# Two attentions, a projection and an expert routing: reordered products, an earlier start of the experts, fewer stores

### What is the reference?

```python
x = x + attention0(ln(x))   # 16 heads of 8; scores + gate(x) * position_bias; softmax; output projection
x = x + experts(ln(x))      # 16 experts: best 2 of 4 groups, then 4 experts; weights sum to 1; plus a shared expert
x = x + attention1(ln(x))   # 8 heads, q and k of 64, value of 128 per head; heads added up
x = x + fp4_ffn(ln(x))      # 352 hidden; inputs and weights rounded to 4 bits in blocks of 16

# routing
scores = sigmoid(x @ w_gate.T)                       # 4096 tokens x 16
group  = top2(scores.reshape(T, 4, 4)).sum(-1)       # keep the 2 best groups
w, idx = top4(scores where group kept);  w = w / (w.sum(-1) + 1e-6)
```

### What was edited?

The fill rows of the key table are stored by 6 transfers in place of 16. In the projection ScalarE writes the 16-bit high part itself, from PSUM, where VectorE cast it. In the first attention the sums of the item before are turned after the sixth tile (`OUT_STEP` 5) and divided in the seventh. Routing moves into the experts' block: only the first chunk is weighed and turned ahead of the first unit, the rest inside the first frame, in the place of the attention's buffer. In the second attention every unit from the fourth on carries the value product of three units before, and both halves of the sums are split behind the reads of tile 0.

```diff
@@ phase_weights, sync engine
-                    for b in range(B):
-                        tok = slice(b * N, (b + 1) * N)
-                        sp.dma_start(g.d_k[x, :, 3 * D0:3 * D0 + 2, tok], farw[:, x, 0:1, :].to_broadcast([H0, 2, N])).then_inc(tab_stored, 16)
-                        sp.dma_start(g.d_k[x, :, 3 * D0 + 2, tok], farw[:, x, 1, :]).then_inc(tab_stored, 16)
+                    for row, part in enumerate((0, 0, 1)):
+                        sp.dma_start(g.d_k[x, :, 3 * D0 + row, :].rearrange("h (b n) -> h b n", b=B),
+                                     farw[:, x, part:part + 1, :].to_broadcast([H0, B, N])).then_inc(tab_stored, 16)
@@ phase_project0, scalar engine
+            act.wait_ge(stored[u], 16 + (n - u) * (11 * 16 // 2))
             act.wait_ge(s.q_psum, done(n))
-            nc.scalar.activation(qk32[:, u, 0, :], ps[:, Q, :], ACT.Identity, bias=g.bqk[:, 0:1], scale=float(SCALE0)).then_inc(s.q_biased, 1)
+            nc.scalar.activation(qk32[:, u, 0, :], ps[:, Q, :], ACT.Identity, bias=g.bqk[:, 0:1], scale=float(SCALE0))
+            nc.scalar.activation(qk16[:, u, 0, 0, :], ps[:, Q, :], ACT.Identity, bias=g.bqk[:, 0:1], scale=float(SCALE0)).then_inc(s.q_biased, 1)
...
@@ phase_project0, vector engine
-                ins = nc.vector.tensor_copy(qk16[:, u, i, 0, :], qk32[:, u, i, :])
-            link(ins)
-            for i in range(2):
                 ins = nc.vector.tensor_tensor(qk16[:, u, i, 1, :], qk32[:, u, i, :], qk16[:, u, i, 0, :], ALU.subtract)
@@ phase_attend0
-    OUT_STEP, M_STEP = 2, 4
+    OUT_STEP, M_STEP = 5, 4
...
@@ route_parts (was phase_route), vector engine, behind the ranks
+        def weigh(t0, t1):
+            sl, k = sc[:, t0:t1, :], t1 - t0
+            link(v.tensor_tensor(sl, sl, rank[:, t0:t1, :], ALU.mult))
+            link(v.tensor_reduce(total[:, t0:t1], sl, AX.X, ALU.add))
...
+            v.tensor_tensor(parts[:, t0:t1, NE:2 * NE], sl, hi16[:, t0:t1, :], ALU.subtract).then_inc(r.ready, 1)
+
+        weigh(0, CT)
+        r.weigh_rest = lambda: weigh(CT, NT)
...
+    def turn_shares(pe, c):
+
+        pe.wait_ge(r.ready, 1 if c == 0 else 2)
+        pe.wait_ge(r.moved, 1 if c == 0 else 1 + c)
+        for k in range(CT):
+            ins = nc.tensor.transpose(ps[0:2 * NE, bank_of(c), k * P:(k + 1) * P], parts[:, c * CT + k, :], g.ident[:, :])
+        ins.then_inc(r.turned, 1)
...
@@ phase_experts, tensor engine
+        routing.turn_weights(pe)
         for f in range(2):
-            up(0, 0, f)
+            up(0, 0, f, True)
+        routing.turn_shares(pe, 0)
+        pe.wait_ge(routing.moved, 2)
+        pe.wait_ge(routing.cleared, 2)
+        for f in range(2):
+            nc.tensor.matmul(ps[:, COMB + f, :], g.expert[:, f, :], g.combT[:, 0:CHUNK], start=True, stop=True).then_inc(s.up_psum, 1)
...
+                if first and 2 <= f <= NC:
+                    routing.turn_shares(pe, f - 1)
@@ phase_experts, vector engine
+        routing.choose(dve)
         for f in range(2):
             unit(0, 0, f)
+        routing.weigh_rest()
@@ phase_attend1, tensor engine
-                    for behind in {4: (0,), 5: (1, 2), 6: (3,)}.get(unit, (unit - 3,) * (unit > 6)):
-                        values(h, b, *divmod(behind, 2))
+                    if unit >= 3:
+                        values(h, b, *divmod(unit - 3, 2))
@@ phase_attend1, vector engine
-                if t in (0, 1) and not first:
-                    split_y(*before, t)
+                if t == 0 and not first:
+                    for half in range(2):
+                        split_y(*before, half)
```

More of the change, by code:

```diff
@@ L210, in _ @@
                 for x in range(2):
-                    for b in range(B):
-                        tok = slice(b * N, (b + 1) * N)
-                        sp.dma_start(g.d_k[x, :, 3 * D0:3 * D0 + 2, tok], farw[:, x, 0:1, :].to_broadcast([H0, 2, N])).then_inc(tab_stored, 16)
-                        sp.dma_start(g.d_k[x, :, 3 * D0 + 2, tok], farw[:, x, 1, :]).then_inc(tab_stored, 16)
-                sp.wait_ge(tab_stored, 16 * (1 + 4 * B))
+                    for row, part in enumerate((0, 0, 1)):
+                        sp.dma_start(g.d_k[x, :, 3 * D0 + row, :].rearrange("h (b n) -> h b n", b=B),
+                                     farw[:, x, part:part + 1, :].to_broadcast([H0, B, N])).then_inc(tab_stored, 16)
+                sp.wait_ge(tab_stored, 16 * (1 + 6))
             @block.scalar
@@ L431, in phase_project0 @@
     stored = [sem(f"a_stored{u}") for u in range(2)]
-    LINKS = 4
+    LINKS = 3
     def store_k(sp, n, u):
@@ L501, in step @@
             act.wait_ge(s.qk_parts, done(n - 2))
+            act.wait_ge(stored[u], 16 + (n - u) * (11 * 16 // 2))
             act.wait_ge(s.q_psum, done(n))
-            nc.scalar.activation(qk32[:, u, 0, :], ps[:, Q, :], ACT.Identity, bias=g.bqk[:, 0:1], scale=float(SCALE0)).then_inc(s.q_biased, 1)
+            nc.scalar.activation(qk32[:, u, 0, :], ps[:, Q, :], ACT.Identity, bias=g.bqk[:, 0:1], scale=float(SCALE0))
+            nc.scalar.activation(qk16[:, u, 0, 0, :], ps[:, Q, :], ACT.Identity, bias=g.bqk[:, 0:1], scale=float(SCALE0)).then_inc(s.q_biased, 1)
             act.wait_ge(s.k_psum, done(n))
-            nc.scalar.activation(qk32[:, u, 1, :], ps[:, K, :], ACT.Identity, bias=g.bqk[:, 1:2]).then_inc(s.k_biased, 1)
+            nc.scalar.activation(qk32[:, u, 1, :], ps[:, K, :], ACT.Identity, bias=g.bqk[:, 1:2])
+            nc.scalar.activation(qk16[:, u, 1, 0, :], ps[:, K, :], ACT.Identity, bias=g.bqk[:, 1:2]).then_inc(s.k_biased, 1)
             if not last:
@@ L889, in bank_free @@
             if ring[at] == "o":
+                if isinstance(item, int) and item == 0:
+                    pe.wait_ge(s.m_moved, done(1))
                 pe.wait_ge(s.o_ready, done(item - 1))
@@ L1048, in item_steps @@
                     at = ring.index("o")
-                    bank_free(h, b, at)
+                    if left >= 1:
+                        bank_free(h, b, at)
                     turn_o(*before, at)
@@ L1304, in _ @@
                 pipeline(dve, [(2, add_stats), (3, normalise)])
[L1307 to L1376, removed]
-                    dve.wait_ge(summed, counts[1])
[L1378 to L1410, removed]
-                        nc.tensor.transpose(ps[:, W_BANKS[i], x:y], g.wgud[0:y - x, at:at + P], g.ident[0:y - x, 0:y - x])
-                for c, (x, y) in enumerate(FC):
-                    ins = nc.tensor.transpose(ps[0:y - x, W_BANKS[2], c * P:(c + 1) * P], g.wgud[:, UPS + x:UPS + y], g.ident[:, :])
-                ins.then_inc(w_turned, 1)
-                pe.wait_ge(ready, 1)
-                pe.wait_ge(w_moved, 1)
-                for c in range(NC):
-                    for k in range(CT):
-                        ins = nc.tensor.transpose(ps[0:2 * NE, c, k * P:(k + 1) * P], parts[:, c * CT + k, :], g.ident[:, :])
-                    ins.then_inc(turned, 1)
-            @block.scalar
-            def _(act):
-                act.wait_ge(w_turned, 1)
-                for i in range(2):
-                    nc.scalar.copy(g.wguT[:, i, :], ps[:, W_BANKS[i], 0:FI])
-                for c, (x, y) in enumerate(FC):
-                    ins = nc.scalar.copy(g.wdT[0:y - x, c, :], ps[0:y - x, W_BANKS[2], c * P:(c + 1) * P])
-                ins.then_inc(w_moved, 1)
-                for c in range(NC):
-                    act.wait_ge(turned, c + 1)
-                    nc.scalar.copy(g.combT[0:2 * NE, c * CHUNK:(c + 1) * CHUNK], ps[0:2 * NE, c, :])
@@ L1435, in phase_experts, with route_parts, part, choose @@
-def phase_experts(nc, g, a, ctx, block):
+def route_parts(nc, g, ctx):
+    sem = lambda name: ctx.enter_context(nc.semaphore(name))
+    room = g.attn[:, :, :].rearrange("p t e -> p (t e)")
+    at = [0]
+    def part(shape, dt=F32):
+        n = int(np.prod(shape)) // (2 if dt == F16 else 1)
+        x = room[:, at[0]:at[0] + n]
+        at[0] += n
+        x = x.bitcast(dt) if dt != F32 else x
+        if len(shape) == 1:
+            return x
+        if len(shape) == 2:
+            return x.rearrange("p (a b) -> p a b", a=shape[0])
+        return x.rearrange("p (a b c) -> p a b c", a=shape[0], b=shape[1])
+    parts = room[:, 0:NT * 2 * NE].rearrange("p (t e) -> p t e", t=NT)
+    pair = part([2, 2, NT * NG])
+    t2 = part([3, NT, NG])
+    lost = part([NT, NG])
+    masked = part([NT, NE])
+    total = part([NT])
+    lost16 = part([NT, NG], F16)
+    less4 = part([NT, NG], F16)
+    cmp4 = [part([NT, NG], F16) for i in range(3)]
+    rank = part([NT, NE], F16)
+    less16 = part([NT, NE], F16)
+    cmp16 = [part([NT, NE], F16) for i in range(3)]
+    hi16 = part([NT, NE], F16)
+    r = Names()
+    compared, summed, dchain = sem("r_compared"), sem("r_summed"), sem("r_dchain")
+    r.ready, r.turned, r.cleared = sem("r_ready"), sem("r_turned"), sem("r_cleared")
+    w_turned, r.moved = sem("r_w_turned"), sem("r_moved")
+    W_BANKS = (5, 6, 7)
```

(119 more changed lines are left out.)

### What did one profiled run look like?

One profiled execution on the slowest core, in us unless ns is written; L12 is line 12 of the kernel. 1 busy time (PEld: TensorE's weight loads), 2 busy tenths in 40 slices (PEclk: granted clock), 3 DMA queues, 4 the chain that ended last, 5 costly groups with the idle time before them and its releaser, 6 DMA issues.

```text
span 2201.8 us, 56156 instructions
## 1 busy us (share of the span) xinstructions
PE 1982.8 (90%) x17787; PEld 1019.7 (46%) x17787; DVE 1660.6 (75%) x3490; ACT 1315.6 (60%) x2084; POOL 1104.7 (50%) x994
## 2 busy tenths in 40 slices
PE   4689999999999999996599979999999999999776
PEld 3434444444444444445244424444444444444455
DVE  3978888888888888867677776766667666677896
ACT  1246666666666666663356537777777777777421
POOL 1432222222223332233255537877887878778565
PEclk8879999999999999997699989999999999999987
DMA  5622112111122221200012341121111111110000
GB/s 127 183 66 54 52 51 51 51 51 51 52 53 53 53 53 52 53 25 1 0 37 79 100 149 30 30 43 31 30 43 29 44 29 29 43 29 2 1 15 24
DMA packets 127055, 107.09 MB, mean 49 GB/s; under 512 B 39636, under 2 KB 102724, under 8 KB 126956
## 3 DMA queue, kind: packets, MB, share of 16 engines
q1 hardware_dynamic: 120544, 99.83, 17.1%
q10 hardware_dynamic: 6412, 6.18, 1.0%
HBM read 76.01 MB, written 29.53 MB: 48 GB/s over the span
## 4 chain that ended last, share of the span: by engine, by line
PE 36%; DVE 9%; issue 3%; ACT 1%; POOL 1%; SPq 0%; DVEq 0%; DMA 0%; ACTq 0%; POOLq 0%
PE psum L1963 4%; PE psum L1965 4%; PE psum L1964 4%; PE psum L1941 4%; PE psum L1951 4%; PE psum L1952 4%; PE psum L382 2%; PE psum L384 2%; PE psum L383 2%; DVE f_mx L2060 1%; DVE f_yT L2080 1%; PE psum L1980 1%; DVE e_qk L1758 1%; PE psum L1982 1%; PE psum L1981 1%
## 5 line engine op out<-in xcount | busy, mean ns | idle before, releaser
L1103 DVE TENSOR_REDUCE b_mx<-psum 128x1 f32<-128x512 f32 x1024 | 663.9, 686 | 140.3 <-PE psum L920 76.9
L1087 ACT ACTIVATE b_prob<-psum 128x1024 f32<-128x1024 f32 x512 | 524.4, 1024 | 319.2 <-PE psum L952 319.1
L1917 POOL TENSOR_TENSOR combT<-attn,f_phi 128x512 f16<-128x512 f32 x512 | 585.2, 1157 | 163.0 <-ACT f_phi L2043 135.2
L2060 DVE TENSOR_REDUCE f_mx<-psum 128x1 f32<-128x512 f32 x512 | 328.7, 683 | 174.5 <-PE psum L1941 173.9
L2042 ACT ACTIVATE attn<-psum 128x512 f32<-128x512 f32 x512 | 306.4, 598 | 177.8 <-PE psum L1952 177.6
L1000 PE MATMUL psum<-b_prob,combT 128*32 128x256 f32 x4096 | 328.1, 392 | 1.5 <-ACT b_prob L1087 0.5
L852 POOL COPY combT<-v 128x64 f32 (+1 forms) x64 | 15.7, 246 | 597.3 <-PE psum L1000 587.9
L2043 ACT ACTIVATE f_phi<-psum 128x512 f16<-128x512 f32 x512 | 304.1, 594 | 4.9 <-issue 4.9
L952 PE MATMUL psum<-x,b_toep 128*128 128x79 f16 (+1 forms) x4224 | 267.2, 208 | 0.0
L855 POOL TENSOR_TENSOR x<-flip,grev 128x1024 f16<-128x1024 f16 x128 | 240.6, 1901 | 0.0
L952 PEld LDWEIGHTS psum<-x,b_toep 128*128 128x128 f16 x4224 | 235.6, 99 | 9.1 <-issue 2.6
(11 more groups left out here) (321 smaller groups left out, 3367.6 us busy)
## 6 DMA issues: line engine op xcount, KB each, us to landing
f_qk<-d_qk SPq DMA_DIRECT2D x192, 128.0 KB, 2.9
d_qk<-e_qk SPq DMA_DIRECT2D x64, 256.0 KB, 2.6
b_toep<-d_line SPq DMA_DIRECT2D x128, 64.0 KB
b_q<-d_q SPq DMA_DIRECT2D x128, 54.0 KB
d_k<-a_qk SPq DMA_DIRECT2D x48, 128.0 KB, 2.4
b_toep<-d_line SPq DMA_DIRECT2D x128, 32.0 KB
b_q<-b_m SPq DMA_DIRECT2D x256, 1.0 KB
b_q<-d_q SPq DMA_DIRECT2D x128, 27.0 KB
```

What stands on the lines that cost most here:

```text
L1087: nc.scalar.activation(prob[:, t % 4, :].rearrange("p (a n) -> p a n", a=2), ps[:, EXP + 2 * (t % 2):EXP + 2 * (t % 2) + 2, :], ACT.Exp).t ...
L1103: nc.vector.tensor_reduce(mx[:, b, t, half:half + 1], ps[:, bank, :], AX.X, ALU.max).then_inc(s.max_read, 1)
L1917: nc.gpsimd.tensor_tensor(plo[:, t % 4, at], prob[:, t % 4, at], phi[:, t % 4, at], ALU.subtract).then_inc(s.plo_ready, 1)
L2060: nc.vector.tensor_reduce(mx[:, b, t, half:half + 1], ps[:, bank + half, :], AX.X, ALU.max).then_inc(s.max_read, 1)
```

### What were the times without the change?

| profiled execution | value |
|---|---|
| its own time | 2203.6 us |
| its span | 2201.8 us |
| TensorE matmul busy (PE) | 1982.8 us, 90% |
| VectorE busy (DVE) | 1660.6 us, 75% |
| ScalarE busy (ACT) | 1315.6 us, 60% |
| GpSimd busy (POOL) | 1104.7 us, 50% |
| projection, 75 to 90 us: PE / DVE / ACT busy | 11.98 / 14.31 / 4.97 us of 15 |
| first attention, 200 to 900 us: PE / DVE busy | 672.34 / 575.35 us of 700 |
| routing, 1060 to 1070 us: PE / DVE busy | 0.00 / 10.00 us of 10 |
| second attention, 1450 to 2000 us: PE / DVE busy | 540.47 / 380.92 us of 550 |

### What happened to the run time?

Slower: a run takes 0.98% more time than it did.

The changed kernel took 2230.99 us (median of five runs, 2223.14 to 2263.83) against 2204.99 us for the kernel before, run beside it (five runs, 2204.3 to 2207.87). The two medians lie 26 us apart. The ratio, taken over the fast runs and so without the slow one of 2263.83 us, is 1.0098, 95% interval 1.0054 to 1.0142: about 22 us, between 12 and 31. In the 32 runs of the kernel before that were taken beside the experiments its median was 2209.18 us (2201.84 to 2255.64), so it scatters more than the five runs show. The forecast was 2215 us, 2196 to 2231: the median lies inside by 0.01 us.

A forecast was written before the change was run, and what follows sets the result against it. TensorE was taken to bound both attentions, waiting for VectorE where it waits. Second attention +23, first 0, routing -5, projection -4, stores -2.5 us gave +11.5, shaded to +8: 2215 us, range 2196 to 2231.

The forecast's parts named there:

- the side: Whole kernel: slower by over 0.2%, chance 0.57; within 0.2% 0.16; faster by over 0.2% 0.27.
- Second attention: Second attention: both splits ahead of VectorE's read of maxima cost TensorE about 0.9 us per item, +23 us over 31 items.
- the loop edges: Second attention's loop: its edges, one in four items, hide part of the loss of about 0.9 us per item.
- First attention: First attention: moved divide frees one wait but holds a bank; item stays near 13.5 us: 0, give or take 15.
- The rival: First attention loses its whole 0.56 us wait in 63 items, -35 us, about 2184 us; chance of faster by over 0.2% 0.27.
- Routing: First weighing to first expert unit: 14 us become about 5; remaining weighing (4 us) and 28 transposes return: -5 us.
- Projection and stores: Projection: two VectorE casts leave each chunk, ScalarE gets two operations, -4 us; ten fewer stores of 0.47 us, -2.5 us.

### Why was the prediction right on the side and short in the size?

**Main cause.** The change is slower because its new order of work in both attentions makes TensorE wait longer for VectorE, and because it delays the weight rounding that VectorE does at the end of the first one: with both old orders back in the changed kernel, the kernel took 0.9943 of the time before, against 1.0098 with them changed, 34 us of difference. With the second attention's old order alone it went from 1.0098 to 1.0008 (20 us), with the first attention's alone from 1.0098 to 1.0041 (12.6 us); each of these differences is uncertain by 12 to 13 us. The traces have less scatter: the second attention took 740.2 and 740.3 us with its new order and 717.2 and 718.5 with its old one in otherwise changed kernels. The first, without the items that wait for TensorE's code, took 870.0 to 870.7 us with the new order and 861.4 to 863.1 with the old one.

That 2230.99 us lies inside the range up to 2231 is luck, as the terms below and the wait of 7.1 us under "Outside the sum" show. The side was forecast for a reason that held, the second attention.

**Second attention: +23 us forecast, 23.0 us measured for the order.** The step said that splitting both halves of the item's sums ahead of the reads of maxima delays the two score products that need the PSUM banks of those reads, by about 0.9 us per item (an item is one head of one sequence). It took the wait before as 0.50 us; the trace has 0.32 and 0.50, one for each product. That is what happened: the first of these products now waits 1.09 us where it waited 0.32, and the item grew from 22.58 to 23.35 us, 0.77 us; with the old order put back the stage took 717.24 us in place of 740.22. The agreement of the two totals is in part luck, as 0.9 us was too much and the loop edges took off nothing. The step also had the value products that are moved ahead fill part of the wait. With these products moved and the splits left apart the item still took 23.02 us, as one of them stood 0.74 us for its bank. What the splits in one go cost without them was not run.

**The loop edges: wrong.** The step said that the loop's edges, one item in four, hide part of the loss. In the changed kernel they hide nothing: its items at the edges take 23.35 us as the others do. With the old order in the changed kernel the stage is 9.0 us shorter than in the kernel before, as the item at each of the six edges takes 22.68 us where it took 23.8 to 24.8. Those were waits of ScalarE, with nothing shown that it waited for: 0.7 to 1.3 us in front of one exponential at four of the edges, and 1.6 to 1.9 us in front of the first exponential of the round at all six. They are gone in the changed kernels, so the stage grew by 14.0 us only; why they went is argued in the last section and not shown.

**First attention: 0 forecast, 11 to 13 us measured.** This is the step that failed. It said that the divide of an item's sums, which moves with their turn (the transpose on TensorE) behind the sixth tile, frees the reads of maxima and then holds a bank that the next tiles wait for, and that the two come out even: followed tile by tile, the item stays near 13.5 us. Both effects are there. The wait behind the joined maxima shrank from 0.56 to 0.34 us, and the two steps that the turn and the divide left got shorter by 0.36 and 0.27 us. The two steps that they went to grew from 1.51 and 1.52 to 2.01 and 1.97 us. On the mean the item grew from 13.50 to 13.62 us. An eighth of a microsecond was rounded away, and it counts about 60 times: 7 to 8 us. The other part was not looked for at all: at the end of the stage 16 us of weight rounding stand behind the divide in VectorE's order, and a later divide starts them 3.6 us later against the last exponential. The hidden term of moving an operation was what comes after it in the last round. The rival, that the whole wait of 0.56 us goes and 35 us with it, did not come: 0.22 us of the wait went.

**Routing: -5 forecast, about -3.3 measured.** The weighing of one chunk, its turns and its copy were put at 5 us and took 4.2, so that the ranking's stage fell by 9.8 us. The return of the rest of the weighing was put at 4 us, with the turns of the other chunks counted as nothing on top; the experts' stage is 6.5 us longer, and 5.2 to 6.3 in the four kernels with parts of the change taken back. No run had the routing alone put back.

**Projection and stores: -6.5 forecast, -5.8 in the trace.** The projection's stage went from 70.83 to 66.09 us, near the 4 us forecast. The same code took 70.29 and 72.01 us in two of the other runs and 66 in the rest. Between 65 and 80 us TensorE's granted clock was 0.83 and 0.84 in those two and 1.00 in the others and in the kernel before, so the gain shows where the clock is the same and is not steady. Ten stores fewer of 0.47 us would be 4.7 us; the forecast took 2.5 without a reason, and the stage fell by 1.05. The six stores that are left take 5.54 us to issue where the sixteen took 7.4, as each of them takes 0.92 us in place of 0.47.

**Outside the sum.** One wait of 7.1 us, most likely for TensorE's code, fell into the profiled execution after the change, none into the one before. It is neither a cost of an order nor a gain of another: the kernel with only the first attention's old order shows it as well, in the tenth item, and so does the one with only the second's, in the 42nd. How many of these waits the other executions had is not known, so what share of their scatter they make (2186.48 to 2215.56 us in nine of the ten runs of the kernel with both old orders) is not shown. The feed-forward stage is 3.05 us longer. It took 155.36 and 156.10 us in the changed kernel and in the one with the second attention's old order alone, and 151.9 to 152.3 in the other four. Between 30 and 45 us after the last exponential TensorE's granted clock was 0.50, the lower of its two levels (1.2 of 2.4 GHz), in these two and a mean of 0.69 to 0.72 in the four. What set the clock there was not tried and stays open.

### What carries over to other kernels?

When an operation is moved on an engine that another one waits for, follow the order of both engines through the whole round, keep the tenths, and multiply: 0.12 us in 60 items and 0.77 us in 30 decided this case. Then look at the last round, where work that belongs to the next stage may stand behind the moved operation. A change in several parts is judged part by part: here the kernel without the two new orders, with the stores, projection and routing changed, took 13 us less than before, and the two orders cost 34, so the three parts alone are worth keeping. By the traces not all of the 13 us is their own work: 7.7 us are the second attention's, where ScalarE's waits at the loop edges went away.

### What was not expected of the hardware?

In these kernels loops paid for their code, and how much hung on more than the loop. In the traces the first item of a round of the first attention's loop was 5.8 to 7.2 us longer in some rounds of some executions, with TensorE idle for 4.52 us at once in the one after the change. Each such item went with nine packets of 16 KB more on one instruction queue (33, 42 and 60 packets with none, one and three of them), all nine within that round after the change. The Trainium skill, page "Runtime: NRT & Kernel Launch", section "Instruction fetch mechanics", says that code is fetched in blocks of 16 KiB and that a taken branch whose target is not held makes the engine wait for a fetch. The trace agrees with that on this queue: the packets have this size (0.69 MB in 42), and the waits stand at the first item behind the loop's branch. On the other instruction queue the packets have 8 KB (0.54 MB in 66), and there the measurement decides. Why most rounds go without such a wait is not shown here.

ScalarE paid at every edge of the second attention's loop before the change, and no longer after it. Its timeline before, at such an edge:

```profile
1436.32 0.60 ACT L2042 ACTIVATE attn<-psum 128x512 f32<-128x512 f32 x1 [1.80 <-PE psum L1952]
...
1437.29 0.60 ACT L2042 ACTIVATE attn<-psum 128x512 f32<-128x512 f32 x1
1438.88 0.60 ACT L2043 ACTIVATE f_phi<-psum 128x512 f16<-128x512 f32 x1 [0.99 <-issue]
```

The wait of 0.99 us has nothing that it waits for, and neither has most of the 1.80 us, as the product that it is put down to had ended at 1434.39. Four packets of the other instruction queue fall between 1432 and 1441 us, around this edge. After the change no exponential in this stage waits for long with nothing shown, and 32 of the 40 packets of that queue in the stage are gone. The loop's own instructions on ScalarE are the same in both kernels, so that it is the place of the code is likely, but it was only argued: no run moved the code alone.
